# Decoder layer on one core: layer 2's first five steps placed inside layer 1's last ones, and output weights split in another place and order

### What does this kernel compute?

```python
# layer 1, x is 8 x 128 x 512
qkv = x @ w_qkv                       # 32 query heads, 8 key and 8 value heads of 128
scores = einsum('bqhgd,bkhd->bhgqk', q, k) * D ** -0.5
attn = softmax(scores + bias)         # causal, bias falls with the square root of distance
x = layernorm(x + einsum('bhgqk,bkhd->bqhgd', attn, v).reshape(B, S, 4096) @ w_o)
# layer 2, keys and values from context (128) and x (128)
kv = concatenate([context, x], axis=1)
q, k, v = rms_norm(x @ Wq, q_norm_w), rms_norm(kv @ Wk, k_norm_w), kv @ Wv
x = layernorm(x + (softmax(q @ k.T / sqrt(128)) @ v) @ Wo)
# feed-forward with low-rank additions
x = layernorm(x + ffn(x))
```

### Which lines change?

The one `step` function of each engine becomes two, `first` (layer 1) and `second` (layer 2). Steps -3 to 1 of layer 2 run inside steps 61 to 65 of layer 1, in TensorE's order between the value product and the output projection. For this, buffers that only one layer used are now alive in both, layer 2's values and queries change places in QH and QL, and near the passage layer 1's last key/value projection is made three steps ahead instead of two.

The output weights are split in the order of heads 2, 3, 0, 1, and the projection adds the heads in that order. ScalarE and GpSimd split layer 1's in the step b = 1 instead of 2. Layer 2's are split in the step b = 2, first of all on ScalarE and GpSimd, instead of last in b = 1. ScalarE may overwrite heads 2 and 3 as soon as the projection before has read them (`o_part`).

Further moves: layer 1's key/value weights are split at b = 5 instead of 6 (ScalarE, VectorE); ScalarE and VectorE take layer 1's new keys and values two steps ahead and later in their step; VectorE transposes layer 1's probabilities before it splits those of the step before; the normalising of a row block is on GpSimd instead of VectorE; some of layer 2's splits of queries, keys and query weights change their place in the steps b = 2, 4 and 5.

```diff
-FIRST_CROSS = {STEPS: (-3, -2, -1)}
-NORM_TURN = ({STEPS - 4 + i: i for i in range(6)}, {0: 6, 1: 7})
+CROSS = {STEPS - 3 + i: i - 3 for i in range(5)}
+NORM_TURN = ({STEPS - 4 + i: i for i in range(6)}, {2: 6, 3: 7})
-AHEAD = (2, 3)
+LAST_KV = STEPS - 4
+O_ORDER = (2, 3, 0, 1)
...
+        def crossing(second, g, b):
+            if peeled(g) and B * g + b in CROSS:
+                s = CROSS[B * g + b]
+                second(s // B, s % B)
...
 # TensorE, project_out
-                for h in range(HPG):
+                for n, h in enumerate(O_ORDER):
...
+                    if b == 1 and n == 1:
+                        mm.then_inc(o_part, 1)
...
+            def first(g, b):
+                s = B * g + b
+                early_kv = peeled(g) and s == -2
+                if live(g, b, 0):
+                    scores(0, g, b)
+                if early_kv:
+                    project_kv(0, g, b, 2)
+                if live(g, b, -2):
+                    weigh_values(0, s - 2, b - 2)
+                if q_live(0, g, b):
+                    project_q(g, b)
+                if live(g, b, 1):
+                    turn_keys(g, b)
+                if kv_one(g, b) and not early_kv:
+                    project_kv(0, g, b, 2)
+                crossing(second, g, b)
+                if peeled(g) and s in NORM_TURN[0]:
+                    turn_norm(NORM_TURN[0][s])
+                if live(g, b, -2):
+                    project_out(0, g, b)
+                if kv_two(g, b):
+                    project_kv(0, g, b, 3)
...
 # ScalarE
-            def split_wo(w):
+            def split_wo(a, g):
+                w = g + G * a
                 act.wait_ge(in_o, 16 * (w + 1))
-                for h in range(HPG):
+                need(act, o_part, w)
+                for h in O_ORDER:
+                    if h == O_ORDER[2]:
+                        need(act, o_done[a], B * g)
+                        if a == 1 and peeled(g) and g == 0:
+                            act.wait_ge(o_done[0], STEPS)
                     high(woH[:, h], rawko[:, h * D:(h + 1) * D]).then_inc(act_wo, 1)
...
+            def first(g, b):
...
+                if kv_one(g, b):
+                    high_new_values(0, s + 2, b + 2)
+                if live(g, b, -1):
+                    high_probs(0, s - 1)
+                crossing(second, g, b)
...
+                if b == 5 and live(g, b, 0) and not last:
+                    split_wkv(g + 1)
+                if kv_two(g, b):
+                    high_new_values(0, s + 3, b + 3)
+                    split_wkv(g + 1)
+                if b < 4 and refills(0, g):
+                    split_wq(g + 1, b)
+                if b == 1 and live(g, b, 0):
+                    split_wo(0, g)
...
 # VectorE, layer 1 from the split of the outputs on
+                if live(g, b, -2):
+                    low_outputs(0, s - 2, b - 2)
+                if b == 2 and live(g, b, 0):
+                    split_wo(g)
+                if live(g, b, 0):
                     inverse_sums(0, s)
-                if a == 0 and live(g, b, 1):
+                if live(g, b, 1):
                     dve.wait_ge(act_k[0], s + 2)
                     low(KHL[:, (b + 1) % 2, 1, 0:S], ...).then_inc(dve_k[0], 1)
...
+                if live(g, b, 0):
+                    turn_blocks_p(0, g, b)
+                if kv_one(g, b):
+                    low_new_values(0, s + 2, b + 2)
+                if live(g, b, -1):
+                    low_probs(0, s - 1)
+                crossing(second, g, b)
...
 # GpSimd
+            def norm_apply(a, c):
+                pool.wait_ge(ln_ve[a], c + 1)
+                pool.tensor_tensor(rstd[:, c:c + 1], ve[:, c:c + 1], mhalf[:, 0:1], ALU.pow).then_inc(ln_rs[a], 1)
+                pool.wait_ge(ln_rs[a], c + 1)
+                pool.tensor_scalar(acc[:, c, :], acc[:, c, :], mv[:, c, 0:1], rstd[:, c:c + 1],
+                                   ALU.subtract, ALU.mult).then_inc(ln_ok[a], 1)
...
+            def first(g, b):
+                if live(g, b, 0):
+                    normalise(0, s)
+                if b == 1 and live(g, b, 0):
+                    split_wo(g)
...
+            def second(g, b):
+                if b == 2 and live(g, b, 0):
+                    split_wo(w)
+                if live(g, b, 0):
+                    normalise(1, s)
```

More of the change, by code:

```diff
@@ L244, in build, with steps @@
         l3_bn, l3_mv, l3_ve, l3_rs, l3_ok, out_ok = (sem(n) for n in ("l3_bn", "l3_mv", "l3_ve", "l3_rs", "l3_ok", "out_ok"))
-        def steps(eng, step, last):
+        def steps(eng, first, second, last):
             for s in range(-4, B):
-                step(0, s // B, s % B)
+                first(s // B, s % B)
             with eng.Fori(1, G - 1) as g:
                 for b in range(B):
-                    step(0, g, b)
+                    first(g, b)
             for s in range(STEPS - B, STEPS + 2):
[L255 to L259, removed]
+                first(s // B, s % B)
+            for s in range(2, B):
+                second(0, s)
             with eng.Fori(1, G - 1) as g:
                 for b in range(B):
-                    step(1, g, b)
+                    second(g, b)
             for s in range(STEPS - B, last):
-                step(1, s // B, s % B)
+                second(s // B, s % B)
+        def crossing(second, g, b):
+            if peeled(g) and B * g + b in CROSS:
+                s = CROSS[B * g + b]
+                second(s // B, s % B)
         def refills(a, g):
@@ L372, in fetch_qk @@
                              dQK[b % 2].rearrange("k r q c -> (k r) (q c)")).then_inc(qk_in, 16)
-            def step(a, g, b):
+            def first(g, b):
+                if not live(g, b, 0):
+                    crossing(second, g, b)
+                    return
                 s = B * g + b
[L376 to L388, removed]
+                last = g == G - 1
+                if last and b == 0:
+                    load_context(0)
+                    load_context(1)
+                if b == 7 and not last:
+                    load_bias(g + 1)
+                send_p(0, g, b)
+                fetch_p(0, s)
+                if b >= 4 and not last:
+                    load_q(g + 2, b - 4)
+                if last and b < NC - 1:
+                    load_context(2 * b + 2)
+                    load_context(2 * b + 3)
+                if b == 3:
+                    load_kv(g + 1)
+                if b == 7:
+                    load_o(g + 1)
+                crossing(second, g, b)
+            def second(g, b):
+                s = B * g + b
+                w = G + g
+                if by_dma(1, g, b, -1):
                     fetch_p(1, s - 1)
-                if a == 1 and live(g, b, 2):
+                if live(g, b, 2):
                     fetch_qk(g, b)
[L392 to L401, removed]
+                if live(g, b, 0) and g < G - 1:
                     if b < 3:
@@ L431, in _ @@
                 load_q(1, m)
[L432 to L437, removed]
+            for s in range(STEPS + 2):
+                first(s // B, s % B)
+            for s in range(2, STEPS):
+                second(s // B, s % B)
             sp.wait_ge(kv_done[1], STEPS)
@@ L634, in step, with second @@
+            def second(g, b):
+                s = B * g + b
+                tail = peeled(g) and s >= STEPS
+                if live(g, b, 0):
+                    scores(1, g, b)
                 if tail and live(g, b, -2):
[L635 to L636 removed]
+                    project_out(1, g, b)
+                if peeled(g) and BY_PE < s <= STEPS:
                     turn_probs(s - 1)
[L638 to L639 removed]
@@ L653, in step @@
-                if a == 1 and peeled(g):
+                if by_dma(1, g, b, -2):
+                    weigh_values(1, s - 2, b - 2)
+                if peeled(g) and s == -3:
+                    project_q_heads(g, b)
+                    project_kv(1, g, b, 3)
+                elif live(g, b, 3):
+                    project_kv(1, g, b, 3)
+                    project_q_heads(g, b)
+                if peeled(g) and s in NORM_TURN[1]:
+                    turn_norm(NORM_TURN[1][s])
+                if peeled(g):
@@ L668, in _ @@
                 pe.transpose(ps[:, B_P1, i % 4 * P:(i % 4 + 1) * P], ident[:, :], ident[:, :])
-            steps(pe, step, STEPS + 2)
+            steps(pe, first, second, STEPS + 2)
             lora_in(0)
@@ L795, in step, with high_queries_keys @@
+            def high_queries_keys(g, b):
                 s = B * g + b
[L796 to L806 removed]
@@ new lines, in first @@
+                if kv_two(g, b):
[5 more added lines that the diff above has]
+                    split_wo(0, g)
+                if last and b < NC:
+                    for n in range(2):
+                        act.wait_ge(in_c[n], 16 * (b + 1))
+                        high(cH[:, b, n * HALF:(n + 1) * HALF], rawc[:, n]).then_inc(act_c, 1)
@@ new lines, in second @@
```

(134 more changed lines are left out.)

366 lines of the change are left out of this document (142 added, 224 removed).

### What did one profiled run look like?

The page is one execution under the profiler, slowest core; times in us unless marked ns, Lnnn a source line. Parts: engine busy times, 40 slices in busy tenths (PEclk is TensorE's granted clock), DMA queues, the critical chain, the costliest instruction groups (busy, mean ns, idle before and its releaser), DMA issues.

```text
span 1477.6 us, 25664 instructions
## 1 busy us (share of the span) xinstructions
PE 1400.2 (95%) x7746; PEld 1199.1 (81%) x7746; DVE 1072.2 (73%) x1887; ACT 844.1 (57%) x2881; POOL 565.5 (38%) x898
## 2 busy tenths in 40 slices
PE   8999999999999997889999999999999999996898
PEld 6888888887888876778888888888888888885666
DVE  5777777777777767567777776777767777786877
ACT  4544445554545454456676666766666676664552
POOL 1313232323232234344344443544444444442454
PEclk9999999999999999989999999999999999998899
DMA  6232323233333343355766657666566675654001
GB/s 235 79 114 81 119 79 114 83 115 85 106 85 106 89 132 100 100 159 157 216 205 179 198 161 216 188 188 203 160 212 183 198 204 162 186 163 148 22 1 57
DMA packets 156424, 206.42 MB, mean 140 GB/s; under 512 B 17627, under 2 KB 114395, under 8 KB 154163
## 3 DMA queue, kind: packets, MB, share of 16 engines
q1 hardware_dynamic: 156339, 205.51, 47.1%
HBM read 129.42 MB, written 76.02 MB: 139 GB/s over the span
## 4 chain that ended last, share of the span: by engine, by line
PE 45%; issue 26%; DVE 11%; POOL 9%; ACT 5%; DMA 3%; SPq 1%; POOLq 0%; DVEq 0%; ACTq 0%
PE ps L594 11%; PE ps L519 10%; PE ps L479 9%; POOL pr L1314 6%; PE ps L579 5%; PE ps L553 5%; PE ps L699 2%; ACT pr L837 2%; POOL pr L1312 1%; DVE nmax L1114 1%; POOL wqL L1291 1%; DVE wqL L972 1%; POOL woL L1291 1%; DMA rawq<-in_wq 1%; DVE OL L972 1%
## 5 line engine op out<-in xcount | busy, mean ns | idle before, releaser
L1312 POOL TENSOR_TENSOR pr<-pr,rsum 128x128 f32<-128x128 f32 (+1 forms) x128 | 68.8, 538 | 693.8 <-DVE rsum L1040 693.8
L594 PE MATMUL ps<-woH,OH 128*128 128x512 f32 x512 | 207.4, 405 | 42.3 <-DVE OL L972 36.7
L837 ACT ACTIVATE pr<-ps,nbias,qsc 128x256 f32<-128x256 f32 x256 | 141.1, 561 | 118.5 <-DVE nbias L1119 118.5
L594 PE MATMUL ps<-woL,OH 128*128 128x512 f32 x512 | 203.6, 398 | 0.0
L594 PE MATMUL ps<-woH,OL 128*128 128x512 f32 x512 | 203.3, 397 | 0.0
L734 ACT ACTIVATE OH<-ps 128x512 fp32r<-128x512 f32 x128 | 76.8, 600 | 212.2 <-PE ps L579 212.1
L1314 POOL TENSOR_SCALAR pr<-pr,rsum 128x128 f32<-128x128 f32 (+1 forms) x384 | 181.6, 488 | 0.0
L1069 DVE STREAM_TRANSPOSE pT<-pr 128x512 f32<-128x512 f32 (+1 forms) x125 | 121.4, 971 | 64.0 <-POOL pr L1314 64.0
L594 PEld LDWEIGHTS ps<-woH,OH 128*128 128x128 f32 x512 | 98.2, 192 | 71.3 <-DVE OL L972 42.8
L519 PE MATMUL ps<-wkH,xH 128*128 128x256 f32 x512 | 150.2, 293 | 4.0 <-DVE wkL L972 2.7
L972 DVE TENSOR_TENSOR PL<-PT,PH 128x512 fp32r<-128x512 f32 x186 | 122.7, 685 | 32.7 <-ACT PH L734 32.6
(11 more groups left out here) (170 smaller groups left out, 4183.5 us busy)
## 6 DMA issues: line engine op xcount, KB each, us to landing
turned_p<-pT SPq DMA_DIRECT2D x244, 128.0 KB, 2.3
PT<-turned_p SPq DMA_DIRECT2D x61, 512.0 KB, 3.6
turned_qk<-qkT SPq DMA_DIRECT2D x256, 96.0 KB, 2.0
QKt<-turned_qk SPq DMA_DIRECT2D x64, 384.0 KB, 3.6
rawq<-in_wq SPq DMA_DIRECT2D x64, 256.0 KB, 3.4
rawko<-in_wo SPq DMA_DIRECT2D x16, 1024.0 KB, 7.6
turned_p<-pT SPq DMA_DIRECT2D x256, 64.0 KB, 1.8
PT<-turned_p SPq DMA_DIRECT2D x64, 256.0 KB, 2.7
```

Of the source, the lines that this page charges most:

```text
L594: mm = pe.matmul(ps[:, B_Y, :], l, r, start=h == 0 and i == 0, stop=h == HPG - 1 and i == 2)
L837: x = act.activation(pr[:, h, :].rearrange("p (j k r) -> p k j r", j=2, k=4), keys, ACT.Exp, bias=nbias[:, h:h + 1], scale=qsc[:, b % 2, h ...
L1312: pool.tensor_tensor(pr[:, 0, 0:n], pr[:, 0, 0:n], rsum[:, 0:1].to_broadcast([P, n]), ALU.mult)
```

### How long did it take before?

| | before |
|---|---|
| median of three runs | 1477.82 us (1476.76 to 1478.41) |
| the profiled execution's own time | 1479.53 us |
| span of the profile | 1477.6 us |
| TensorE busy | 1400.2 us, 95% |
| VectorE busy | 1072.2 us, 73% |
| ScalarE busy | 844.1 us, 57% |
| GpSimd busy | 565.5 us, 38% |
| bytes through the DMA queues | 206.42 MB |

### Faster or slower?

The kernel now needs 1.7% less time.

| | before | after |
|---|---|---|
| median | 1478.12 us (1476.76 to 1480.09, four runs) | 1453.60 us (1451.38 to 1455.75, four runs) |
| ratio | | 0.9833, 95% interval 0.981 to 0.9857 |
| the profiled execution's own time | 1479.53 us | 1455.72 us |
| span of the profile | 1477.6 us | 1453.8 us |
| TensorE busy | 1400.2 us | 1392.9 us |

A forecast was written before the change was run, and what follows sets the result against it. The prediction took TensorE to bound the kernel before and after the change. From 1477.8 us it subtracted 7 for the passage and 5 for layer 1's head groups, giving 1465.8, forecast as 1466 us, range 1456 to 1477.

The forecast's parts named there:

- TensorE bounds the kernel, and its work stays as it is: Whole kernel: TensorE busy 476.9 of 500 us in layer 1, 460.4 of 470 in layer 2; only idle and low-clock time can go.
- The passage between the layers, 7 us: From 600 to 665 us: interleaved layers fill each other's pauses, 7 us back of 10.9 us idle and low-clock time.
- Layer 1's change of head groups, 5 us: Layer 1, between head groups: earlier weight splits give back 5 of 7.6 us of TensorE's waits for woL and wkL.
- The strongest way to the other side: Layer 1's ordinary steps: new order delays TensorE 0.4 us in each of 64 steps, 25.6 us, 1491 us; chance of slower 0.14.
- Nothing counted for layer 2: Layer 2's steps: only 9.6 us idle in 470, so no gain or loss was counted for its splits' new place.

### Why was the prediction right or wrong?

The measured 1453.6 us lie below the range of 1456 to 1477 us: the change made the kernel faster, as forecast, but by 24.5 us where 12 had been named.

**TensorE bounds the kernel, and its work stays as it is: right.** 7746 matmuls in both. All gain is pauses and time at the lower clock.

**The passage between the layers, 7 us: the right mechanism, with a size that was partly luck.** The stretch that holds it became 8.2 us shorter. With the passage alone undone that stretch was 150.1 us long, against 149.9 before the change and 141.7 after it, and the kernel took 1464.6 us, 11.0 us more than the changed one. Each layer's first or last steps do fill the other's pauses there. But the prediction read only 8.7 us of pauses, from 600 to 665 us, where the whole stretch from 560 to 710 us held 149.9 - 129.0 = 20.9. (Of the waits from 100 to 600 us, the longest row, 8.9 us for OL, was not among those it listed, and 7.9 of it lies behind 560 us.) And the 8.2 us are a difference of two things: a move in layer 2, told below, took about 4 us away in this stretch. With that move undone the passage was 136.9 us, 13.0 less than before. The clock took its part, as the prediction had it: its mean in the stretch went from 0.94 to 0.96, by an estimate about 3 us (6% of 149.9 against 4% of 141.7).

**Layer 1's change of head groups, 5 us: the step that failed.** This is the main cause of the measured outcome: layer 1's ordinary steps gained 21.4 us. Cut at the same two output projections, they took 496.6 us before and 475.2 after, with TensorE busy in 475.21 of them. The prediction took its term from two rows of waits, 7.6 us for woL and wkL, and left the 5.3 us for QL "as they are". The runs showed in its place:

- The new order of work in the ordinary steps of ScalarE and VectorE carries 14 to 15.0 us of it. With this order alone put back the kernel took 1466.2 us, 12.6 us more than the changed one, the stretch took 490.2 us, and the waits for QL (4.7 us) and wkL (2.6 us) were back. The split of new queries stood behind the older probabilities and behind a wait for GpSimd; now it comes first. With only this half of the order put back the kernel took 1460.6 us, with only the later values and key/value weights 1456.0 us. So the wait that had been left out was the one with most behind it.
- The earlier split of the output weights, which the prediction had as its main item there, carries 5 to 6.0 us. With it alone put back the kernel took 1458.8 us and the stretch 481.2.
- 15.0 and 6.0 make 21.0 of 21.4 us. The lower bounds leave out the stretch's last step, about 1 us longer in both runs, and as long in two kernels with layer 1 unchanged. By the medians the two are 12.6 and 5.2: the profiled execution of the changed kernel was 2.1 us above its median, with a passage of 141.7 us where these two had 139.0 and 139.2.

The size was off for a second reason. The rows of TensorE's own waits held 12.7 us of the 21.4 in that stretch of the kernel before. The four largest rows of its weight loader's waits were 21.1 us, and all of them 24.0. A better estimate was at hand without them: 20 of the 55 steps there were undisturbed and took about 8.63 us, and 55 of that length are 474.7 us, against 496.6 us measured.

**The strongest way to the other side, a new order that delays TensorE by 0.4 us in each step: the opposite happened.** The prediction saw that the order could matter and gave it only the wrong sign. After the change 52 of the 55 steps between layer 1's steps 2 and 57 took the undisturbed 8.63 us, and none took over 8.9.

**Nothing counted for layer 2: wrong, by -7.3 us.** Its middle became longer, 609.8 instead of 602.5 us. The cause is a move that the prediction did not price: the split of probabilities, put off from b = 4 to b = 5 behind the next maxima, makes the value product wait about 2.15 us in each of six groups, 12.9 us in all, and 2.75 us in a seventh group inside the passage. With this placement undone the kernel took 1440.9 us, 12.7 us less than the changed one, the stretch 600.0 us and the passage 136.9. This kernel is 37 us faster than the one before the change, so the move took back a third of what the rest of the change gains. Against the 602.5 us of before, the rest of the change gained 2.5 us there; whether this is the output weights' new place in layer 2 or the moved splits of queries and keys was not tried. The same holds for the 2.3 us at the end, with the normalising on GpSimd.

A part of layer 2's loss is the clock, which fell behind two of these six pauses. At the first it was 1.00 from 750 to 755 us, with a pause of 2.15 us in it, and 0.66 from 755 to 760 us. The Trainium skill, "TensorE: Matmul & The Clock Gate", section "What's actually happening", says that throttled is the default state and that activity releases the throttle. By that rule a wait can cost more than its own length, and the trace agrees: in four of the six groups the step with this pause took 13.59 us, and in the two in which the clock fell behind it about 15.10 us. In the passage the clock was 0.50 from 660 to 665 us behind the pause of 2.75 us.

### What carries over to other kernels?

Compare a pipelined loop's steps with its undisturbed step before adding up waits: steps times (measured minus undisturbed) is what is lost. The waits of the matmuls gave too little in layer 1 (12.7 of 21.9 us, 496.6 - 474.7), and those of the weight loader a little too much (24.0). In layer 2 before the change the matmuls' 9.6 us were the closer ones: six steps there took 12.9 us instead of 11.15, 10.5 us together, and the weight loader's waits were 13.2. In an engine that works in program order, put first what the next consumer on the bottleneck waits for, and put behind it what waits for a third engine; here that was worth 12.6 us by the medians, and moving layer 2's steps 11.0. Do not put a split that the bottleneck needs behind work that waits for that same bottleneck, as the change did with layer 2's probabilities behind the next maxima. A large edit of a tuned schedule is a sum of gains and losses, and cutting both traces at the same piece of work finds each part by itself.

### What did the runs show of the hardware?

A subtraction on VectorE with both inputs in SBUF was slowed while GpSimd ran one of its own, which itself took as long as alone. In the kernel before, VectorE needed 3.10 us for its two output weight splits beside GpSimd's two of 2.99 us; in the changed kernel GpSimd's two, which took 3.02 us, had ended at 182.11 us (179.09 + 3.02), and VectorE's two took 1.28 us:

```profile
186.71 3.10 DVE L972 TENSOR_TENSOR woL<-rawko,woH 128x512 fp32r<-128x512 f32 x2
...
186.27 2.99 POOL L1291 TENSOR_TENSOR woL<-rawko,woH 128x512 fp32r<-128x512 f32 x2 [4.93 <-ACT woH L734]
```

```profile
183.19 1.28 DVE L1036 TENSOR_TENSOR woL<-rawko,woH 128x512 fp32r<-128x512 f32 x2
...
179.09 3.02 POOL L1372 TENSOR_TENSOR woL<-rawko,woH 128x512 fp32r<-128x512 f32 x2 [1.60 <-ACT woH L768]
```

The Trainium skill, "SBUF — State Buffer", section "Who interferes with whom", says that a VectorE instruction with two SBUF inputs contends with a GpSimd instruction that reads SBUF. The trace agrees: VectorE's two took 1.8 us more beside GpSimd's (3.10 - 1.28). With the place of layer 1's output weight splits alone put back they took 2.56 us. How much of the 6.0 us of the output weights' place is this contention, and how much the exponentials that stood behind ScalarE's splits, was not told apart.
